# State sums of a Mamba tower: matmuls with the identity in place of transposes, in eight units of each chunk

**Trace summary.** One profiled execution on the slowest core, in us unless ns is written; L12 is line 12 of the kernel. 1 busy time (PEld: TensorE's weight loads), 2 busy tenths in 40 slices (PEclk: granted clock), 3 DMA queues, 4 the chain that ended last, 5 costly groups with the idle time before them and its releaser, 6 DMA issues.

```text
span 1245.2 us, 13347 instructions
## 1 busy us (share of the span) xinstructions
PE 1002.9 (81%) x4502; PEld 678.8 (55%) x4502; DVE 1005.5 (81%) x1145; ACT 639.2 (51%) x1033; POOL 886.3 (71%) x418
## 2 busy tenths in 40 slices
PE   6566996897699779859967996797675688989998
PEld 6334554655464565537545654654463665666554
DVE  1767898999999999999899999989999966454231
ACT  2357575467556655755675565557543421323332
POOL 2358989888998988899898989989998823111000
PEclk9966988898799689879977997998686689999999
DMA  8013444444544444444444454454575300000011
GB/s 236 0 61 128 138 143 165 138 145 144 172 135 142 156 157 153 131 162 142 154 155 145 137 182 140 138 167 137 173 256 178 127 1 1 1 1 1 1 34 34
DMA packets 85631, 149.73 MB, mean 120 GB/s; under 512 B 11873, under 2 KB 17719, under 8 KB 85145
## 3 DMA queue, kind: packets, MB, share of 16 engines
q1 hardware_dynamic: 85180, 148.37, 36.2%
q10 hardware_dynamic: 384, 0.52, 0.1%
HBM read 146.24 MB, written 2.62 MB: 120 GB/s over the span
## 4 chain that ended last, share of the span: by engine, by line
PE 52%; DVE 17%; issue 8%; POOL 7%; ACT 5%; DMA 3%; SPq 0%; POOLq 0%; DVEq 0%; ACTq 0%
PE psum L636 15%; PE psum L703 11%; DVE psum L1381 9%; PE psum L967 4%; PE psum L679 4%; DVE state L1388 4%; PE psum L644 3%; POOL state L538 3%; DMA b_bc<-bc_scratch 3%; PE psum L893 3%; POOL state L527 2%; PE psum L869 2%; PE psum L942 2%; DVE state L1381 2%; PE psum L856 2%
## 5 line engine op out<-in xcount | busy, mean ns | idle before, releaser
L527 POOL TENSOR_TENSOR state<-dtu,b_bc 128x1024 f32<-128x1024 f32 x256 | 597.6, 2357 | 71.3 <-PE psum L703 71.2
L703 PE MATMUL psum<-ident,state 128*128 128x128 f32 x2048 | 316.8, 313 | 183.7 <-DVE state L1388 172.3
L703 PEld LDWEIGHTS psum<-ident,state 128*128 128x128 f32 x2048 | 277.9, 163 | 278.1 <-DVE state L1388 155.6
L1078 ACT ACTIVATE psum<-dt,a_neg 128x512 f32<-128x512 f32 x512 | 332.5, 682 | 186.3 <-DVE state L1388 152.3
L1381 DVE TENSOR_TENSOR_SCAN psum<-psum,state 128x512 f32<-128x512 f32 x176 | 205.3, 1212 | 20.1 <-ACT psum L1078 16.5
L1381 DVE TENSOR_TENSOR_SCAN psum<-psum,carry,state 128x512 f32<-128x512 f32 x176 | 215.8, 1272 | 5.7 <-ACT psum L1078 4.7
L1388 DVE TENSOR_TENSOR state<-psum,c_bc 128x1024 f32<-128x1024 f32 x176 | 215.3, 1223 | 5.5
L636 PE MATMUL psum<-normT,fold_w 128*128 128x512 f32 x448 | 201.5, 592 | 0.2 <-ACT normT L1004 0.2
L538 POOL TENSOR_TENSOR state<-state,c_bc 128x1024 f32<-128x1024 f32 x80 | 188.4, 2356 | 13.7 <-issue 13.7
L636 PEld LDWEIGHTS psum<-normT,fold_w 128*128 128x128 f32 x448 | 80.6, 190 | 81.5 <-issue 81.5
L1381 DVE TENSOR_TENSOR_SCAN state<-psum,carry,state 128x512 f32<-128x512 f32 x80 | 98.0, 1267 | 6.0 <-ACT psum L1078 6.0
(11 more groups left out here) (128 smaller groups left out, 1121.8 us busy)
## 6 DMA issues: line engine op xcount, KB each, us to landing
b_bc<-bc_scratch SPq DMA_DIRECT2D x256, 256.0 KB, 3.6
c_bc<-bc_scratch SPq DMA_DIRECT2D x256, 256.0 KB, 3.7
w<-in_w SPq DMA_DIRECT2D x2, 1024.0 KB, 8.0
out<-resid SPq DMA_DIRECT2D x8, 256.0 KB, 2.1
conv_bc<-in_f_conv_w SPq DMA_DIRECT2D x1, 1024.0 KB, 8.6
conv_bc<-in_b_conv_w SPq DMA_DIRECT2D x1, 1024.0 KB, 12.0
proj_w<-in_proj_w SPq DMA_DIRECT2D x1, 635.2 KB
ids<-in_ids SPq DMA_DIRECT2D x1, 512.0 KB
```

The source lines that it names most:

```text
L527: pool.tensor_tensor(state[:, n % RING, :, :], dtu_s[slot_of(c)][:, 2 * pair:2 * pair + 2, :], b_bc[:, r, :].unsqueeze(1).to_broadcast([P, ...
L703: mm = pe.matmul(y_block(t, m2), state[:, n % RING, m2, t * P:(t + 1) * P], ident[:, :], is_transpose=True, start=(opens and t % 2 == 0 an ...
L1078: act.activation(banks[:, m2, :], dt_s[slot_of(c)][:, m, :], ACT.Exp, scale=a_neg[:, d, q, m:m + 1]).then_inc(decay_ready, 1)
```

**Timings so far.**

| | before |
|---|---|
| time, median of 3 runs | 1244.44 us (1244.17 to 1252.53) |
| profiled execution: its own time, its span | 1246.95 us, 1245.2 us |
| TensorE (PE) busy | 1002.9 us, 81% |
| weight loads (PEld) busy | 678.8 us, 55% |
| VectorE (DVE) busy | 1005.5 us, 81% |
| ScalarE (ACT) busy | 639.2 us, 51% |
| GpSimd (POOL) busy | 886.3 us, 71% |

**Computes.**

```python
dA = jnp.exp(dt[..., None] * A)
dBu = dt[..., None] * Bm[:, :, None, :] * u[..., None]

def step(h, ins):
    dA_t, dBu_t, C_t = ins
    h = dA_t * h + dBu_t
    y = jnp.einsum('bdn,bn->bd', h, C_t)
    return (h, y)
...
y = jnp.swapaxes(ys, 0, 1) + u * D
y = y * jax.nn.silu(z)
return jnp.einsum('bld,ed->ble', y, out_w)
```

**Change tried.** In units 21, 22, 23, 25, 26, 27, 30 and 31 of each chunk the eight instructions that add a unit to the sum are issued as ordinary matmuls of the state with the identity; in the other units they remain transposes. Operands, order, waits and accumulation are the same.

```diff
+BY_MATMUL = (21, 22, 23, 25, 26, 27, 30, 31)
...
                         mm = pe.matmul(y_block(t, m2), state[:, n % RING, m2, t * P:(t + 1) * P], ident[:, :],
-                                       is_transpose=True, start=(opens and t % 2 == 0 and m2 == 0),
+                                       is_transpose=i not in BY_MATMUL, start=(opens and t % 2 == 0 and m2 == 0),
                                        stop=(REDUCED_RANK[n] % NST == 0),
                                        skip_group_check=True)
```

**Forecast.** The prediction took VectorE and GpSimd to bound each chunk's last 31 us. The z projection queue's -12 to +6 us over seven chunks, taken as about -4, gave 1240 us, between 1229 and 1252.

**Effect.** New time over old: 1.0112, so slower.

The changed kernel takes 1263.67 us (median), the kernel before 1251.34 us in the runs beside it: a ratio of 1.0112, with a 95% interval of 1.0083 to 1.0141. One of the twelve executions of the changed kernel took 1578.71 us at a granted clock of 0.645, a slow state, and the ratio leaves it out. The profiled execution of the changed kernel has a span of 1260.5 us, 15.3 us over the 1245.2 us before.

What follows compares the result with a forecast made beforehand.

Steps and rivals of the forecast that it cites:

- It fits into the spare 9.6 us: Last 31 us of each chunk: eight matmul groups add 7.3 us to TensorE, which has 9.6 us to spare.
- Only one place puts TensorE on the chain: After unit 28: transposes of units 28, 29, 27 and the last two z projections, 9.5 us, before the next decay.
- The z projections themselves: Queue after unit 28, in seven chunks: net -1.8 us with the clock up, +0.9 as before; -12 to +6 us.
- 0.91 us for one group at full clock: Each changed group: eight matmuls take 1.95 us where eight transposes take 1.04 us, so 0.91 us more.
- The way to 1294 us: Clock stays at 1.2 GHz, TensorE needs 37.8 of 31.6 us: +6 us in eight chunks; slower by over 1%, chance 0.12.

**Why the prediction was wrong.**

The prediction was 1240 us, between 1229 and 1252, most likely within 1%. Measured were 1263.67 us, 1.1% slower.

The main cause is the order on TensorE at one place. At unit 21 TensorE adds unit 21 first and unit 19 second. As matmuls, unit 21 is 16 records in place of 8, and the two additions, partly at half clock, took 4.3 to 5.2 instead of 3.7 us. GpSimd needs unit 19's buffer for the drive of unit 25, waits 3.5 instead of 1.9 us there (mean of six chunks), is busy without a gap afterwards, and passes the delay to VectorE. Call dense stretch the time, from the additions after unit 2 on, in which TensorE works without a gap until it projects x for the next chunk. Six chunks lost 20.0 us, 13.6 between the dense stretches and 6.4 in them; the longer waits at this drive sum to 9.7 of the 13.6.

That it is the order is shown by two kernels with the same eight groups as matmuls and the same two extra matmuls that start each chunk's dense stretch at full clock. With unit 21 added first the kernel took 1263.51 us, 1.0112 of the kernel before (1.0054 to 1.0171); with unit 19 added first 1239.53 us, 0.9897 (0.9845 to 0.9948). The kernel before with the extra matmuls took 1244.20 us, 0.9963. From it to the first of the two, the wait at the drive of unit 25 grew from 2.0 to 5.1 us, 18.7 us over six chunks, of the 20.1 us that these chunks lost. Without the extra matmuls the same change of order won hardly anything (1261.11 us), since the dense stretches lost to the clock what the order won. Not shown is how much the order would win in the kernel before, all transposes; a part of the 24 us may be that. Nor does unit 21 act alone: with the extra matmuls and only unit 21 as matmuls the kernel took 1252.64 us, 1.0015, about a third of the loss; there the additions at unit 21 found full clock in one chunk (a wait of 0.57 us) and half clock for a part or all of them in the others (3.3 to 5.5 us).

- "It fits into the spare 9.6 us", that is, the 7.3 us of added matmuls cost nothing because TensorE is idle that long in the chunk's last stretch. This step failed. The spare time is real (TensorE is idle for 7.7 us of the stretch after the change), but it lies at other moments: 6.3 us of it in front of unit 28. And the group of unit 21 lies outside: it ended in the kernel before at 634.0 us, where the stretch that was summed begins; in the 20 us ahead of that TensorE was busy for 18.07 us. Work that is put into a queue delays what stands behind it at that moment, whatever is idle later.
- "Only one place puts TensorE on the chain", the z projections. This failed too. A second place stood in the profile before: GpSimd waited 1.5 us for TensorE at the drive of unit 25 and was then busy in 31.41 of 31.60 us. A short wait of an engine that has no slack can be a place on the chain.
- The z projections themselves: the prediction gave them -1.8 us with the clock up and +0.9 with the clock as it was. From the first transpose of unit 28 to the end of the last z projection they took 8.9 us before and 8.8 us after in one chunk, 8.4 and 10.0 us in the next. The first group ran at half clock as before (1.97 us), behind 6 us in which TensorE was idle. The clock of 0.88 instead of 0.76 was won elsewhere.
- 0.91 us for one group at full clock was right (16 records took 1.95 us), but unit 21's group ran partly at half clock, where it costs up to twice that: the two additions there took up to 1.5 us more.
- Not foreseen at all: the clock where the next chunk's dense stretch starts. In every second chunk of the changed kernel its first 16 transposes ran at half clock, 3.68 instead of 1.97 us, 2.2 us with the four after them; in six chunks 6.4 us of the 20 lost.
- The way to 1294 us, with the clock at half throughout and TensorE as the engine that sets the pace, did not come either: the clock in the stretch rose from 0.76 to 0.88, and TensorE has idle time in every chunk's end.
- Won was the tail behind the last chunk, 4.5 us, where the granted clock rose from 0.97 to 1.00 (the last output projection took 7.17 instead of 9.15 us).

The parts can't be added as if they were independent. With unit 21 put back to transposes and the other seven groups left as matmuls the kernel took 1273.02 us, although the stretches between the dense ones got 5.7 us shorter over six chunks: the dense ones got 14.0 us longer, as all of them now began at half clock. Why the clock is up at one start and not at another, with 4 to 7 us of idle time before it each time, stays open; the runs show only that an edit far away moves it.

**What to carry to other kernels.**

Before adding work to an engine with idle time, look up what stands behind that work in the engine's program order and who waits for it; here a wait that grew by 1.6 us on an engine with hardly a gap cost time, and 7.7 us of idle time elsewhere in the stretch did not help. Where two additions stand next to each other, issue first the one whose buffer is needed first. And when a clock depends on what the engine did just before, undoing one part of a change can make the kernel slower still: hold the clock even (here by two extra matmuls) before comparing parts.

**What the runs showed of the hardware.**

Ordinary float32 matmuls of 128x128 took about twice a transpose: 16 records in 1.95 us against 8 in 1.04 us at full clock. The Trainium skill (Perfetto Trace Analysis, section Transposes) says that logical transposes should be issued as such rather than as standard matmuls; the durations agree. But with unit 19 added before unit 21, and the dense starts held at full clock by two extra matmuls, the kernel with eight groups of matmuls was no slower than the one with transposes and the old order (0.9897, 0.9845 to 0.9948, against 0.9963, 0.9938 to 0.9989, of the kernel before; the intervals overlap). Transposes with the new order were not run, so which form is better there is not shown.

At the end of the last chunk, without projections between them, 24 transposes of the kernel before ran at half clock throughout; in the changed kernel 56 records, most of them matmuls and those of unit 31 among them, stand at that place (TensorE's timeline, before and changed):

```profile
991.54 5.60 PE L703 MATMUL psum<-ident,state 128*128 128x128 f32 x24 [1.66 <-DVE state L1388]
```

```profile
1011.30 9.32 PE L705 MATMUL psum<-ident,state 128*128 128x128 f32 x56 [1.67 <-DVE state L1390]
```

0.23 us a record before, 0.17 after: part of the 56 ran at full clock. The Trainium skill (TensorE: Matmul & The Clock Gate, Part 4: PE-mode transpose) says that transposes do not count as busy time for the clock gate as matmuls do; these rows agree with it, though the busy time before them differs as well. The clock's weight was unexpected: with 4 to 7 us of idle time before it, the start of a dense stretch cost nothing, 2.2 us or about 4.1 us.
